# Merged stage: the second half of V is made in row groups of five tiles instead of six

### What does this kernel compute?

```python
x = x + _L0_cond_ref(x, A, B, ids)        # low-rank term: einsum(x, B[ids]) then A[ids]
dW = einsum('i,ijk->jk', scale * wscale, wq.astype(f32)) + dot(scale, wzp)
W  = weight + dW                           # 8 adapters of 2048 x 2048 int32
db = einsum('i,ij->j', scale * bscale, bq.astype(f32)) + dot(scale, wzp)
x  = x + einsum('bsi,oi->bso', x, W) + bias + db
```

### What was edited?

The eight row groups start every five slots in place of every six. The 16 terms of a row group now lie from one slot ahead of the group to slot 2 of it (before: slot 3), scaling is in slot 2 (before: 3), turning in slot 3 (before: 4), and the sums, the power of two and the scaling stand 2 positions later within their slot. The last row group is turned in slot 38 (before: 46).

```diff
-        ROW_SLOTS = SLOTS // ROWS
-        ROW_TURN, ROW_SCALE = 4, 3
+        ROW_SLOTS = 5
+        ROW_TURN, ROW_SCALE = 3, 2
         X_TURN_AT, V_TURN_AT = (0, 3, 6, 9), (2, 5, 10, 13)
-        ROW_TERMS = ((-1, 12.5, 0), (-1, 14.5, 1), (0, 2, 2), (0, 5, 3), (0, 9, 4), (0, 13, 5), (1, 1, 6), (1, 5, 7),
-                     (1, 9, 8), (1, 13, 9), (2, 1, 10), (2, 4, 11), (2, 10, 12), (2, 13, 13), (3, 1, 14), (3, 3, 15))
+        ROW_TERMS = ((-1, 12.5, 0), (-1, 14.5, 1), (0, 1, 2), (0, 4, 3), (0, 7, 4), (0, 10, 5), (0, 13, 6), (1, 1, 7),
+                     (1, 4, 8), (1, 7, 9), (1, 10, 10), (1, 13, 11), (2, 0.5, 12), (2, 2, 13), (2, 3.5, 14), (2, 5, 15))
         SPREAD_AT, ROWS_AT = 15, 15.5
-        V_ABS_AT, V_POW2_AT, V_SCALED_AT = 5.5, 8, 10.5
+        V_ABS_AT, V_POW2_AT, V_SCALED_AT = 7.5, 10, 12.5
```

### What does the profiler show before the change?

How to read it: one execution, slowest core, us unless ns; L and a number is a source line. 1 busy time by engine, 2 the same in 40 slices (tenths; PEclk the granted TensorE clock), 3 DMA queues, 4 the chain that set the end, 5 groups by cost and what they waited for, 6 DMA issues and landing times.

```text
span 1583.8 us, 22689 instructions
## 1 busy us (share of the span) xinstructions
PE 1479.4 (93%) x8946; PEld 837.4 (53%) x8946; DVE 962.7 (61%) x1581; ACT 527.0 (33%) x831; POOL 377.2 (24%) x537
## 2 busy tenths in 40 slices
PE   0558999999999999999999999999999999999998
PEld 0447888885555555555555554444444444444443
DVE  2998989116454545545464539956566666666661
ACT  1765432233434434353534332222222222222220
POOL 2045755421111211112111111111212122222211
PEclk9769999999999999999999999999999999999999
DMA  9989798928485766767676831412222222222220
GB/s 292 371 317 373 290 354 319 374 77 295 181 299 191 266 219 226 257 227 259 216 251 211 275 135 60 148 39 87 94 81 87 81 87 84 96 99 91 95 74 26
DMA packets 82426, 301.12 MB, mean 190 GB/s; under 512 B 18649, under 2 KB 22443, under 8 KB 62992
## 3 DMA queue, kind: packets, MB, share of 16 engines
q1 hardware_dynamic: 51344, 188.26, 34.2%
q10 hardware_dynamic: 14768, 70.13, 12.1%
q0 software_dynamic: 16208, 41.29, 7.2%
HBM read 226.05 MB, written 73.18 MB: 189 GB/s over the span
## 4 chain that ended last, share of the span: by engine, by line
PE 80%; DVE 7%; DMA 5%; issue 4%; ACT 3%; DVEq 1%; ACTq 0%; POOL 0%; SPq 0%
PE acc L1468 34%; PE tr L1533 18%; PE acc L1533 14%; PE acc L1452 5%; PE tr L1361 4%; PE g_ps L1381 2%; DMA vt<-in_x 2%; ACT xf L727 2%; DVE v_nat L1050 1%; DMA wq_sb<-in_wq 1%; DVE half L1050 1%; PE misc L1390 1%; DMA vt<-in_wq 1%; PE tr L1539 1%; DVE xt L1021 1%
## 5 line engine op out<-in xcount | busy, mean ns | idle before, releaser
L1468 PE MATMUL acc<-vt,xt 128*128 128x512 f16 x2304 | 524.3, 379 | 0.0
L1468 PEld LDWEIGHTS acc<-vt,xt 128*128 128x128 f16 x2304 | 222.4, 98 | 233.5
L588 POOL TENSOR_TENSOR out_sb<-out_sb,v_inv 128x512 f32<-128x512 f32 (+1 forms) x88 | 91.9, 1044 | 585.7 <-ACT out_sb L801 585.6
L1050 DVE SCALAR_TENSOR_TENSOR v_nat<-wq_sb,coef,v_nat 128x1024 f32<-128x1024 int32 x166 | 207.6, 1284 | 2.3 <-DMA wq_sb<-in_wq 2.2
L1021 DVE TENSOR_TENSOR xt<-tr,xt 128x512 f16<-128x512 f32 x104 | 71.0, 690 | 177.1 <-ACT xt L734 177.1
L689 POOL TENSOR_TENSOR xt<-xt,v_inv 128x512 f32<-128x512 f32 x55 | 69.7, 1267 | 391.2 <-ACT xt L963 390.8
L1533 PE MATMUL tr<-vt,wq_sb 128*128 128x512 f16 x672 | 149.6, 379 | 0.8 <-issue 0.8
L1533 PE MATMUL acc<-half,wq_sb 128*128 128x512 f16 x672 | 149.6, 379 | 0.0
L1452 PE MATMUL acc<-vt,half 128*128 128x256 f16 x1152 | 130.0, 273 | 0.6 <-ACT out_sb L801 0.5
L1452 PEld LDWEIGHTS acc<-vt,half 128*128 128x128 f16 x1152 | 112.4, 98 | 14.6 <-ACT out_sb L801 1.2
L801 ACT ACTIVATE out_sb<-acc,x_sc 128x512 f32<-128x512 f32 (+1 forms) x80 | 48.0, 599 | 202.5 <-PE acc L1473 123.7
(11 more groups left out here) (203 smaller groups left out, 1902.0 us busy)
## 6 DMA issues: line engine op xcount, KB each, us to landing
wq_sb<-in_wq SPq DMA_DIRECT2D x128, 512.0 KB, 5.4
wq_sb<-in_wq SPq DMA_DIRECT2D x38, 1024.0 KB, 7.2
x_nat<-in_x ACTq DMA_DIRECT2D x27, 1024.0 KB, 7.2
xt_parts<-xt ACTq DMA_DIRECT2D x26, 1024.0 KB
wq_sb<-xt_parts SPq DMA_DIRECT2D x42, 512.0 KB, 4.2
vt<-in_wq SPq DMA_DIRECT2D x16, 1024.0 KB, 9.1
out<-out_sb POOLq DMA_DIRECT2D x56, 256.0 KB, 3.1
out<-xt POOLq DMA_DIRECT2D x55, 256.0 KB, 2.8
```

What stands on the lines that cost most here:

```text
L588: pool.tensor_tensor(own, own, v_inv[:, cols], ALU.mult).then_inc(out_ready, 1)
L1050: dve.scalar_tensor_tensor(dst, whole, coef[:, 0, a:a + 1], dst, ALU.mult, ALU.add).then_inc(wq_used, 1)
L1468: pe.matmul(bank[:], xt[:, slot, px, k, :], v_columns(half, pv, k, col, TILE), start=(k == 0 and s == 0), stop=False)
```

### How long did it take before?

| | us |
|---|---|
| time, median of 3 | 1587.31 |
| the profiled execution, its own time | 1585.45 |
| its span | 1583.8 |
| merged stage, first and last tile in the chain of waits | 353.84 to 934.5 |
| TensorE busy in 760 to 800 | 39.68 of 40 |
| TensorE busy in 800 to 840 | 40.00 of 40 |
| VectorE busy in the same two stretches | 17.56 and 25.47 of 40 |
| ScalarE busy in the same two stretches | 18.99 and 14.17 of 40 |
| share of DMA time in the same two stretches | 0.56 and 0.83 |

### Did it help?

The edit cost 1.4% of the run time.

With the change the kernel took 1610.57 us (median of 4 runs, 1609.37 to 1614.08), against 1587.6 us beside it: 1.0144 times as long, 95% interval 1.0125 to 1.0163. The change costs about 23 us. The profiled execution has a span of 1609.5 us against 1583.8, 25.7 us more.

A forecast was written before the change was run, and what follows sets the result against it. The prediction took TensorE to bound the merged stage, so that only stalls could move the time: 1587.3 - 2.6 (stall removed) + 2.0 (even-slot stalls) = 1586.7 us, range 1584.0 to 1590.0.

The forecast's parts named there:

- TensorE bounds the stage, the time can move only by stalls: Merged stage, 353 to 922 us: TensorE idles only 3.4 us and its work keeps its sum, so only stalls change the time.
- The stall of 3.4 us mostly goes: TensorE's idle time ahead of the low-rank product: V's power of two moves behind the last x group, minus 2.6 us.
- Even slots are a tie, 7.4 against 7.2 us, plus 2 us: Slot 5i + 2, every other row group: ScalarE's chain 7.4 us, TensorE's 11 positions 7.2; four stalls, plus 2 us.
- The wq loads keep pace: wq loads come every 3.8 instead of 4.5 us; four buffers and 5.4 us to land suffice.
- The strongest way to the other side: Four double slots: late x loads delay scaling 1 to 2 us; transpose banks fill; about 1592 us; slower by over 0.2%: 0.16.
- The freed last row blocks give nothing: Last row blocks, freed of V's work by the change: no gain, since TensorE was full there too.

### Why was the prediction wrong?

The forecast was no change, 1586.7 us; measured were 1610.57 us, 1.0144 times before.

**The main cause.** V's last terms stand closer together, four instead of two in the slot of V's sums, so the chain behind them (V's sums, power of two, scaling) ends later, while the two steps of TensorE that hang on it kept their early places: V's turn at position 2 of the next slot, and what stands behind V's sums in ScalarE's order. V's last term was done 5.7 us into its slot before, and 7.7 to 10.6 us after the change. In the even slots, which also hold the scaling of the next block of x, that scaling and its power of two stand between the last term and V's sums, so that these begin 11.0 to 11.3 us into the slot in place of 5.7. V's scaling ended 12.9 us into the slot before (13.2 in one), about 2 us ahead of its turn; after the change it ended at 17.1 to 17.4 us in even slots and at 14.9 to 17.8 in odd ones. TensorE waited for this chain in every row group, by little in one: 21.9 us in the stage in place of 3.4, and a lowered clock beside some of these waits cost 5.1 us more. With V's sums put behind the copy of the low-rank transpose and behind the last group of x, and V's turn moved to positions 8 to 14, terms, pace and loads unchanged, the kernel took 1589.55 us, 1.0003 times before, with 3.5 us of waits in the stage. That late terms start the chain late is read from the traces; no run put the terms alone back.

**"TensorE bounds the stage, the time can move only by stalls."** Right. Its work kept its size, and waits plus low clock account for 23.6 of the 24.6 us that the stage grew.

**"The stall of 3.4 us mostly goes."** Wrong in its sign. The prediction looked at VectorE's order alone, where the power of two (10) had indeed moved behind the last x group (9). But the high half of that group is made by ScalarE, and there V's sums (7.5) still stood ahead of it. In three of the four odd row groups, where V's last term was also held up by late wq pieces, this wait grew to about 2.1 us, 6.2 us together. With half of each piece left out, so that no load was late, it was gone.

**"Even slots are a tie, 7.4 against 7.2 us, plus 2 us."** This is the step that failed most. The durations were near: the chain from x's scaling to the end of V's took 8.2 us in place of 7.4, as V's sums take 2.5 us and not 2.1. The place where the chain starts was wrong. Counted was from position 7, as if the scaling of x began when TensorE is there. In the first such slot TensorE's tile began at 378.7 us and position 7, at 0.65 us each, was at about 383.3; the scaling began at 387.34, since x's power of two stood on VectorE behind four of V's terms in a row, the last done at 386.3. That is 4 us against a computed margin of nothing. TensorE waited 2.6 to 3.8 us in each of the four even slots, 13.0 us together, where the sum had 2.

**What the sum had no term for: the copy of the low-rank transpose.** It stood at position 8.5 and V's sums at 7.5 in ScalarE's order, and the tile can't be closed without it. A copy of 0.26 us cost 10.5 us of waits in four slots. But moving the sums behind it and behind the x group, and nothing else, made the kernel slower still, 1621.95 us: the wait then stood at V's turn, 24.6 us. So the copy is where the lateness is seen, not what makes it. In the first of these slots TensorE had turned what the copy reads by 384.2 us, and the copy began at 391.88, right behind V's sums. The Trainium skill ("PSUM — Partial Sum Buffer", section "Engine vs sequencer instructions") states that the queues of ScalarE and VectorE are strictly first in, first out; the trace agrees, as this copy stood ready for 7.7 us and did not pass the sums.

**"The wq loads keep pace."** Wrong, in part. VectorE waited 12.0 us for them in the stage (before: none), and a piece took 6.0 in place of 5.4 us to land. With half of each piece left out the kernel took 1604.58 us, so the loads made about 6 us of the loss. The step that failed is the use of the mean pace, 3.8 us for a piece: within a row group the terms stand three positions apart, some 2 us (at 0.65 us each), and the last four one and a half. The pace of five slots was not what did harm: at six slots, with the changed positions, it took 1624.22 us with scaling in even slots and 1606.31 with scaling in odd ones. The difference of those two, 18 us, is what sharing a slot with x's scaling costs, net: VectorE's waits for wq were 4.9 us in the first and 18.1 in the second. The 18 us that the odd one still stands above the kernel before, at the same pace and in slots of the same kind, come from the terms. V's last term was done 8.1 to 10.8 us into the slot in place of 5.7, and V's sums followed within 0.04 us and V's scaling in its old distance, so that their later positions cost nothing there. In even slots the position of the sums behind x's scaling does count; the other order was not run.

**"The strongest way to the other side": 1 to 2 us late in four double slots, 1592 us.** The right slots and another reason, so that they were named is in part luck. x did land late (ScalarE waited 3.3 us for it in the first), but x's sums were done 1.8 to 2.6 us ahead of V's last term in all four, so it held nothing up. The size was too small too: it had no waits in the odd row groups (8.9 us) and no clock. The four transpose banks, which it also named, showed no wait in the changed kernel.

**The clock** was not in the sum. It gave 5.1 of the 24.6 us here, and up to 13.6 us in the kernel with one row group per six slots and V's scaling in even slots.

**"The freed last row blocks give nothing."** Right: behind the last row group the slots took 11.4 and 12.4 us, even and odd, the same as slots without V's work before.

### What carries over to other kernels?

A position in an engine's order is not a time. Before steps are packed closer, take from the trace when the chain really starts and ends (here: four of V's terms stood in a slot where two had been, and x's power of two stood behind them), and see in each engine's queue what small copy that TensorE needs stands behind the chain. A period that is changed from even to odd (six slots to five) against a second one of two brings together steps that never met before; check each parity by itself. And a wait of 2 to 3 us in a stage that TensorE fills can cost more than its length, as the clock may drop with it.

### What did the runs show of the hardware?

Single waits of 2.1 to 2.9 us were enough for the granted clock to fall to its lower level, but not each time. Of seven waits of over 2 us in the changed kernel, three (2.9, 2.6 and 2.1 us) went with a fall, 0.83 over the 10 us around each, which is 1.7 us lost; the other four, up to 2.6 us, did not. With V's sums alone moved, four waits of over 5 us lost 10.2 us in place of 5.1; with V's turn moved too, where each wait was under half a microsecond, the loss was 0. The Trainium skill ("TensorE: Matmul & The Clock Gate", section "HAM oscillation — how this bites in real kernels") describes TensorE going back to half rate when waits of about 3 to 5 us break up its work, after every one of them. These traces agree that the clock falls with waits; they differ in that waits of 2.1 us could do it, and in that not each of them did.

On ScalarE, a copy of 0.26 us and the issue of two stores behind it put 1.5 us between x's scaling and V's sums, which had stood 0.08 us apart (V's sums alone moved, against the changed kernel).
